# Attention: a shorter GpSimd tree for the moved unit of row maxima, and outputs scaled a quarter per head

**Trace summary.** How to read it: one execution, slowest core, us unless ns; L and a number is a source line. 1 busy time by engine, 2 the same in 40 slices (tenths; PEclk the granted TensorE clock), 3 DMA queues, 4 the chain that set the end, 5 groups by cost and what they waited for, 6 DMA issues and landing times. The chain is left out here.

```text
span 4040.9 us, 64700 instructions
## 1 busy us (share of the span) xinstructions
PE 3846.3 (95%) x21885; PEld 1473.0 (36%) x21885; DVE 3459.3 (86%) x6466; ACT 2837.3 (70%) x3677; POOL 2415.8 (60%) x3828
## 2 busy tenths in 40 slices
PE   5999999999999999999999999999999999999999
PEld 4777765422222222222222222222222221677776
DVE  8999874588989899898988989898989884699887
ACT  3444443388888888888888888888888887244443
POOL 2344420077787777778777777777877873143333
PEclk8999999999999999999999999999999997999999
DMA  3000002200011010011001001001001000100000
GB/s 150 1 1 4 1 16 85 85 20 22 27 31 29 20 40 20 29 31 28 21 24 36 20 29 31 29 20 39 21 27 33 25 24 8 42 16 17 16 16 22
DMA packets 71811, 116.54 MB, mean 29 GB/s; under 512 B 29304, under 2 KB 50744, under 8 KB 69560
## 3 DMA queue, kind: packets, MB, share of 16 engines
q1 hardware_dynamic: 71480, 112.40, 9.7%
HBM read 73.99 MB, written 28.58 MB: 25 GB/s over the span
## 5 line engine op out<-in xcount | busy, mean ns | idle before, releaser
L1381 DVE TENSOR_REDUCE stats<-ps_b 128x1 f32<-128x512 f32 x3514 | 2221.2, 683 | 164.0 <-PE ps_b L1434 125.9
L1372 ACT ACTIVATE probs<-ps_s 128x1024 f32<-128x1024 f32 x2048 | 1999.1, 1026 | 267.3 <-PE ps_s L1447 260.5
L1434 PE MATMUL ps_b<-w_ffn 48*128 48x512 f16 x4016 | 1273.6, 394 | 72.3 <-DVE stats L1381 45.4
L1447 PE MATMUL ps_s<-w_ffn 51*128 51x512 f16 x4096 | 1214.4, 395 | 63.8 <-issue 59.2
L1460 PE MATMUL ps_o<-probs,w_qkvT 128*32 128x512 f32 x8192 | 1151.5, 636 | 0.0
L1434 PEld LDWEIGHTS ps_b<-w_ffn 48*128 48x128 f16 x4016 | 315.2, 94 | 1337.0 <-DVE stats L1381 1255.8
L1309 POOL TENSOR_TENSOR w_ffn<-w_ffn 128x256 f32<-128x256 f32 x1004 | 593.8, 591 | 341.4 <-ACT w_ffn L1357 302.1
L1311 POOL TENSOR_SCALAR w_ffn<-w_ffn 128x256 f32<-128x256 f32 x1004 | 686.2, 683 | 87.9
L1313 POOL TENSOR_TENSOR w_ffn<-w_ffn 128x256 f32<-128x256 f32 x1004 | 591.9, 590 | 83.9
L884 PE MATMUL ps_gu_f<-w_ffn,zT_f 128*128 128x352 f32 x2048 | 631.1, 461 | 1.3 <-DVE x_res L1584 0.9
L884 PEld LDWEIGHTS ps_gu_f<-w_ffn,zT_f 128*128 128x128 f32 x2048 | 380.9, 191 | 193.1 <-issue 4.2
(11 more groups left out here) (169 smaller groups left out, 3079.6 us busy)
## 6 DMA issues: line engine op xcount, KB each, us to landing
w_ffn<-qk_parts_dram SPq DMA_DIRECT2D x256, 128.0 KB
w_ffn<-qk_parts_dram SPq DMA_DIRECT2D x256, 64.0 KB
qk_parts_dram<-factor SPq DMA_DIRECT2D x32, 256.0 KB, 2.5
qk_parts_dram<-first_group SPq DMA_DIRECT2D x32, 256.0 KB, 2.5
factor<-denom_dram SPq DMA_DIRECT2D x64, 128.0 KB, 5.2
out<-x_res SPq DMA_DIRECT2D x16, 512.0 KB, 2.7
v_then_heads<-y SPq DMA_DIRECT2D x224, 32.0 KB
x_res<-in_L_attn_x SPq DMA_DIRECT2D x3, 2048.0 KB, 18.6
```

The source lines that it names most:

```text
L1372: nc.scalar.activation(probs[:, (2 * at + j % 2) % PROBS, :], ps_s[:, j % 2, :], ACT.Exp, scale=head_scale[g % H]).then_inc(exped, 1)
L1381: nc.vector.tensor_reduce(mx[:, head % SLOTS, k // 4, k % 4:k % 4 + 1], ps_b[:, n % RING, :], AX.X, ALU.max).then_inc(bank_reduced, 1)
L1434: last = nc.tensor.matmul(ps_b[j:j + STRIP, n % RING, :], Q[s][M, qt * P + j:qt * P + j + STRIP], K[s][M, kb * 512:(kb + 1) * 512], start= ...
L1447: last = nc.tensor.matmul(ps_s[j:j + STRIP, half, (c % 2) * 512:(c % 2 + 1) * 512], K[slot][0:ROWS, kt * P + j:kt * P + j + STRIP], Q[slot ...
```

**Timings so far.**

| | before |
|---|---|
| median of 3 executions, us | 4038.53 (4038.38 to 4042.98) |
| the profiled execution, us | 4042.71 |
| its span, us | 4040.9 |
| busy over the span | PE 95%, VectorE 86%, ScalarE 70%, GpSimd 60% |

**Reference program.**

```python
def _L0_attn_ref(x, w_qkv, w_out):
    scale = DIM_HEAD ** (-0.5)
    qkv = jnp.einsum('bte,fe->btf', x, w_qkv)
    qkv = qkv.reshape(b, t, 3, NUM_HEADS, DIM_HEAD)
    q, k, v = (qkv[:, :, 0], qkv[:, :, 1], qkv[:, :, 2])
    scores = jnp.einsum('bihd,bjhd->bhij', q, k) * scale
    weights = jax.nn.softmax(scores, axis=-1)
    attn = jnp.einsum('bhij,bjhd->bhid', weights, v)
    concat = attn.transpose(0, 2, 1, 3).reshape(b, t, NUM_HEADS * DIM_HEAD)
    return jnp.einsum('btf,ef->bte', concat, w_out)
```

**Modification.** The tree on GpSimd stops after its first halving, at 256 columns, and VectorE's reduction of the moved unit reads 256 columns where it read 128. That reduction, the closing of the maxima and the transpose each move one unit earlier. The four parts of the scaling of a group of outputs, which stood in pairs 1 to 4 of one head, stand in pair 5 of four consecutive heads. `WHOLE = 8` matches no pair (they are 0 to 7), so the order strings stay as they are.

```diff
-    NEG_AT, TURN_AT = (6, 2), (6, 6)
+    NEG_AT, TURN_AT = (6, 1), (6, 5)
...
-    HALVINGS = (256, 128)
+    WHOLE = 8
+    HALVINGS = (256,)
     TREE_STEPS = 3 * len(HALVINGS)
-    REDUCE_AT = 2
+    REDUCE_AT = 1
...
-        return FIRST_ORDER if p == 0 else ORDER
+        return FIRST_ORDER if p == 0 else ORDER.replace("E", "M") if p == WHOLE else ORDER
...
-                        if g > 1 and g % GROUP == 1 and 1 <= p <= 4:
-                            scale_part(nc, pool, m, g // GROUP - 1, p - 1)
+                        if p == 5 and g >= GROUP and 1 <= g % GROUP <= 4:
+                            scale_part(nc, pool, m, g // GROUP - 1, g % GROUP - 1)
```

**Forecast.** The prediction took VectorE to set the pace inside a head and the transpose-to-first-score DMA chain to hold its end. 4038.5 + 6 (heads) - 18 (scaling) = about 4027 us, range 3990 to 4060.

**After the run.** The kernel now needs 2.6% less time.

The changed kernel takes 3929.8 us (median of 4 executions, 3928.2 to 3955.95) against 4038.45 us (4037.89 to 4042.98) before: ratio 0.974, 95% interval 0.9703 to 0.9776. That is 109 us less, where 11 us less was forecast, and outside the forecast range.

A forecast was written before the change was run, and what follows sets the result against it.

The forecast's parts named there:

- Inside a head VectorE sets the pace, and the longer reduction costs 0.12 us a pair: Inside a head: VectorE's reductions 4.67 us apart with no idle time; reading 256 columns instead of 128 adds about 0.12 us.
- The chain from the transpose through the DMAs to the first score stays, so the 1.40 us wait is no gain of its own: Head's end: transpose, eight DMA issues, first score keep 6.8 us; removing VectorE's 1.40 us wait for GpSimd counts as no gain.
- From the first score to the next transpose: +0.7 us for six longer reductions, -0.63 us for the transpose one unit earlier, in sum +0.1 us a head: First score to next transpose: +0.7 us and -0.63 us make +0.1 us for each of 63 heads, about +6 us.
- TensorE only arrives earlier and idles longer: Head's end: without the GpSimd wait TensorE reaches its idle time, 1.26 us before the first score, earlier and idles longer.
- The clock is an open term: After the head's end gap, TensorE at 1.2 GHz: a longer slow stretch, 0.6 us more in 63 heads, gives about 4065 us.
- a recovery: After the gap at the head's end: TensorE's clock recovers sooner, giving below 4000 us; no separate chance given.
- the likeliest case: Whole kernel: 4027 us from the head and scaling terms, with no clock term; faster by over 0.2% had chance 0.52.
- The scaling gives 18 us: Seven scaling heads: VectorE's waits for GpSimd, about 0.78 us in each of four pairs, go; up to 22, about 18 us.
- Nothing outside the heads: Whole kernel: the forecast sum held only +6 us from 63 heads and -18 us from scaling heads, no other term.

**Why the prediction was wrong.**

**The main cause of the gain is TensorE's clock.** In the kernel before, TensorE idled about 1.6 us in two pieces at each head's end, and in 48 of 62 heads then ran at 1.2 GHz for about 3.4 us, in some for longer; in the changed kernel it idles 0.55 us in the usual head, and the clock fell in 2 of 62, both times some 19 us behind the head's end. Half-clock time in the 63 steps fell from 207 to 24 us, and the steps from 2599.5 to 2512.6 us. The proof that it is the clock and not the removed waits: with the kernel before left whole and one useless matmul put into the idle time, it took 3955.6 us instead of 4042.5 on the same chip, and its steps 75.5 us less. With VectorE's wait for GpSimd removed but 1.66 us of idle time left, the steps took 2599.1 us, as before. With the wait put back into the changed kernel by one longer tree a head, the clock fell in 35 of 62 heads and the time rose to 4021.0 us; there the wait itself cost 0.48 us a head at full clock, and each fall 1.58 us on top.

Point by point:

- *Inside a head VectorE sets the pace, and the longer reduction costs 0.12 us a pair.* The size came out, 4.67 became 4.82 us, but the mechanism did not, so this was luck. With the short tree alone the reductions take 0.41 instead of 0.28 us and are still 4.67 us apart: VectorE had time to spare and did not set the pace. The 0.15 us came with the reduction being moved one unit earlier, behind which VectorE waits 0.22 us for TensorE in each pair.
- *The chain from the transpose through the DMAs to the first score stays, so the 1.40 us wait is no gain of its own.* Right for the kernel before: with the wait gone there, by a short tree in one pair of eight, it took 4038.7 us, the same as with the wait (the scaling spread in both). The chain is 6.45 us in the usual head and not 6.8, which was read from one of the slower heads, with 10 us at half clock.
- *From the first score to the next transpose: +0.7 us for six longer reductions, -0.63 us for the transpose one unit earlier, in sum +0.1 us a head.* At full clock the sum holds: heads of the kernel before that kept it and had no scaling took 39.40 to 39.49 us, but for two of 39.84 and 40.01, and those of the changed kernel take 39.47. But only one of the two terms is right. With the short tree alone a usual head at full clock takes 39.53 to 39.62 us, so the longer reductions cost about 0.1 us and not 0.7. With the reduction and the closing of the maxima one unit earlier as well it takes 40.07 us, another 0.5. The earlier transpose takes 0.6 back.
- *TensorE only arrives earlier and idles longer.* This is the step that failed, and with it the choice to leave the clock at zero. The idle time did not grow to 1.9 us, it fell from 0.70 + 0.90 to 0.55 us. VectorE's wait of 1.40 us had held TensorE for 0.70 us only, and what TensorE gained by losing it was less than what the earlier placement took back: from the transpose to its last score of the head it now needs 5.90 us, against 5.56 before and 4.80 with the short tree alone. The short tree alone left 1.66 us of idle time in one gap. The earlier reduction and closing took it to 1.15 us, in a kernel of 3962.5 us where the clock fell in only 2 of 62 heads, and the earlier transpose to 0.55 us.
- *The clock is an open term.* It was named, with half clock in the row beside it, and a recovery was said to give below 4000 us. But the likeliest case counted it as zero. The slow stretch stood in the trace behind 48 of 62 heads; its price, 40.95 - 39.46 = 1.5 us, could be read by setting a usual head against one at full clock, and at most 63 x 1.5 = 94 us was by far the largest amount in play.
- *The scaling gives 18 us.* Wrong: 0. The kernel before with this part alone took 4038.7 us (ratio 0.9998, interval 0.9988 to 1.0008), the changed kernel without it 3929.7. The 2.7 us of waits in a scaling head were real, but the head behind it kept the full clock, 39.46 instead of 40.95 us, and with the scaling spread the clock fell in 55 heads instead of 48.
- *Nothing outside the heads.* About 24 us more came from the last head, which in the kernel before ran at half clock throughout (granted clock 0.52 over 58 us). In profiles where it keeps the full clock, the part behind the last closing takes 633 to 635 us instead of 658 to 661. The changed kernel's profiled execution fell there too (659.4 us) and was 25 to 28 us longer than the other three; that these three kept the clock there follows from their spans and clocks, not from a trace. The changed kernel with the scaling put back, 3927.3 us in its profile, does show it in its trace: 634.8 us there, and steps only 4 us shorter. With 87 us from the steps this makes 111 of the measured 109 us.

Open: what exactly decides a fall. The length of the idle time alone does not. No fall came behind a gap of 1.15 us. One of 1.27 us came with a fall in 35 of 62 steps where the long tree stood in one pair of the changed kernel, and in 16 of 62 where the placement alone was changed, though the heads look alike in the trace. Idle times of 1.60 to 1.66 us came with one in most but not all. Also open is why the last head stays slow so long once it has fallen, with TensorE 99% busy in the records.

**What to carry to other kernels.**

Where TensorE is busy nearly always, look for short stretches of half granted clock behind its idle times, and price them by the step of a period that has one against a period that has none; a removed or added wait of another engine is worth what it does to that idle time, not its own length. Test it by filling the idle time with a matmul that nobody reads: if the kernel becomes faster, the clock is the cost. And hold a step that was moved earlier against the pace of the loop: the earlier reduction costs 0.15 us in every pair and is needed only where the closing of the maxima waits for it. With the earlier reduction in two of eight pairs, and the short tree in two, the kernel took 3884.9 us, with both in all eight 3929.8. A term whose size comes out is not yet shown: the 0.12 us a pair forecast for a longer reduction came from something else.

**What the runs showed of the hardware.**

- Idle times of TensorE of 0.70 and 0.90 us, with 0.6 us of matmuls between them, were followed in 48 of 62 heads by a granted clock of 0.50 over about 3.4 us or longer; one gap of 1.66 us was in 52 of 62. The Trainium skill, page "TensorE: Matmul & The Clock Gate", section "Why this matters for your kernels", advises against idle gaps, but of a length several times each of the two; in the runs here the clock fell behind far shorter ones.
- At half clock eight matmuls of 128 x 512 f32 on the values took 1.94 us instead of 1.06, and a fall cost 1.5 us of a head's 39.5.
- In the last head, with scores and values alone, the clock once fallen stayed at 0.50 for about 58 us and cost some 25 us.
- GpSimd's three elementwise steps on 128 x 256 f32 take 726, 844 and 725 ns, and VectorE's reduction goes from 278 ns at 128 columns to 409 ns at 256, both from SBUF. That added nothing to the 4.67 us of a pair.
